# Two feed-forward blocks with the rounded Gelu written by ScalarE, and GpSimd work moved in the last attention layer

## What was changed

In the feed-forward, ScalarE runs Gelu twice on each bank, once into `act_hi` (rounded) and once into `act_full`; VectorE keeps only the subtraction. GpSimd rounds the second weight itself, and adds the output bias to x only after 14 units are split. The split of the second half's norm stands behind units 1 and 2 and not behind units 2 and 4. In layer 3 the cross weights' high parts are made by ScalarE at steps 3, 7 and 11, their low parts by GpSimd a round later than before, and the bias of the first four sequences is added in two pairs, at the ends of rounds 1 and 2, and no longer at once in round 2.

```diff
 feed_forward, gpsimd
             for f in range(FC):
+                pool.tensor_copy(w2_hi[:, f, :], w2[:, f, :]).then_inc(w2_hi_done, 1)
                 pool.wait_ge(w2_hi_done, f + 1)
                 pool.tensor_tensor(w2_lo[:, f, :], ...)
             pool.wait_ge(norm.normed, 4)
+            pool.wait_ge(lo_done, NJ - 2)
             for b in range(0, B, 2):
...
 feed_forward, scalar
-                if j < FC:
-                    act.activation(w2_hi[:, j, :], w2[:, j, :], ACT.Copy).then_inc(w2_hi_done, 1)
                 act.wait_ge(up, j + 1)
+                act.activation(act_hi[:, j // FC, f, :], env.bank[j % 4][:, :], func, bias=b1[:, f:f + 1])
                 wait(act, lo_done, j - 1)
                 act.activation(act_full[:, j % 2, :], env.bank[j % 4][:, :], func, bias=b1[:, f:f + 1])\
...
 feed_forward, vector
-                dve.tensor_copy(act_hi[:, half, f, :], act_full[:, j % 2, :]).then_inc(hi_done, 1)
-                dve.wait_ge(hi_done, j + 1)
                 dve.tensor_tensor(act_lo[:, half, f, :], ...)
-                if j in (AHEAD, AHEAD + 2):
-                    norm.dve_split(dve, 1, [(j - AHEAD) // 2])
+                if j in (AHEAD - 1, AHEAD):
+                    norm.dve_split(dve, 1, [j - AHEAD + 1])
...
 layer3_attentions, gpsimd
             def cross_weights(k):
-                pool.tensor_copy(hi[1][k][:, :, :], raw[1][k]).then_inc(cross_hi, 1)
                 pool.wait_ge(cross_hi, k + 1)
...
-                if r == 2:
-                    whole_bias()
-                    add_bias(0, 4, 0)
...
-                if r < 3:
-                    cross_weights(r)
+                if 1 <= r < 4:
+                    cross_weights(r - 1)
...
+                if r == 1:
+                    whole_bias()
+                if r in (1, 2):
+                    add_bias(*seqs(r - 1), 0)
...
 layer3_attentions, scalar
+                if s in (3, 7, 11):
+                    k = s // 4
+                    act.activation(hi[1][k][:, :, :], raw[1][k], ACT.Copy).then_inc(cross_hi, 1)
...
 layer3_attentions, vector
-                dve.wait_ge(bias_added, 1 if r < 4 else r // 2)
+                dve.wait_ge(bias_added, r // 2 + 1)
```

More of the change, by code:

```diff
@@ L1737, in feed_forward @@
         up, acted = env.sem(name + "_up"), env.sem(name + "_acted")
-        hi_done, lo_done = env.sem(name + "_hi"), env.sem(name + "_lo")
+        lo_done = env.sem(name + "_lo")
         out_up, added = env.sem(name + "_out_up"), env.sem(name + "_added")
```

## What the kernel has to compute

```python
h = layer_norm(x, ln_mlp_scale, ln_mlp_offset)                       # layer 2
x = x + gelu(h @ w_fc1 + b_fc1, approximate=False) @ w_fc2 + b_fc2   # 256 -> 1024 -> 256
# layer 3
x = x + attention(q, k, v of layernorm(x), ltor_mask) @ w_ao + b_ao
x = x + attention(layernorm(x) @ w_q, encoder @ w_kv, cross_mask) @ w_co + b_co
x = x + gelu_tanh(layernorm(x) @ w1 + b1) @ w2 + b2
```

## The kernel as it stood

| what | value |
|---|---|
| time, median of 3 (lowest, highest) | 1011.92 us (1011.62, 1013.49) |
| the profiled execution: its time, its span | 1011.39 us, 1009.6 us |
| busy: PE, VectorE, ScalarE, GpSimd | 93%, 67%, 52%, 40% |
| feed-forward of layer 2, first matmul to last output product | about 725 to 780 us |
| attentions of layer 3 | about 780 to 950 us |
| feed-forward of layer 3 | about 952 us to the end |
| busy in 740 to 750 us: PE, VectorE, GpSimd; mean granted clock | 7.46, 9.86, 10.00 us; 0.83 |
| busy in 800 to 810 us: PE, VectorE, ScalarE, GpSimd | 9.01, 8.87, 8.25, 9.68 us |
| busy in 860 to 870 us: PE, VectorE, ScalarE, GpSimd | 9.69, 9.97, 7.80, 9.27 us |

### Its profile

The page is one execution under the profiler, slowest core; times in us unless marked ns, Lnnn a source line. Parts: engine busy times, 40 slices in busy tenths (PEclk is TensorE's granted clock), DMA queues, the critical chain, the costliest instruction groups (busy, mean ns, idle before and its releaser), DMA issues. The chain is left out here.

```text
span 1009.6 us, 22159 instructions
## 1 busy us (share of the span) xinstructions
PE 935.8 (93%) x7153; PEld 791.7 (78%) x7153; DVE 673.6 (67%) x2252; ACT 523.3 (52%) x1503; POOL 404.6 (40%) x469
## 2 busy tenths in 40 slices
PE   5989988999999999998999999999789889999788
PEld 5746667898989999877989999998568767776568
DVE  3277778556665566575566656657794899999692
ACT  2457755554445554435555454554341668888540
POOL 2188855211332133212023312300370897887570
PEclk9889999999999999999999999999899899999899
DMA  3340003001110011000111000000220000000001
GB/s 118 79 141 2 2 2 105 8 30 39 43 42 10 31 42 42 11 32 12 32 43 43 24 18 10 0 0 1 99 92 1 1 1 2 2 2 2 1 1 43
DMA packets 30582, 30.51 MB, mean 30 GB/s; under 512 B 2955, under 2 KB 29478, under 8 KB 30502
## 3 DMA queue, kind: packets, MB, share of 16 engines
q1 hardware_dynamic: 29158, 28.34, 9.1%
q10 hardware_dynamic: 1344, 1.15, 0.4%
HBM read 28.43 MB, written 1.05 MB: 29 GB/s over the span
## 5 line engine op out<-in xcount | busy, mean ns | idle before, releaser
L1558 ACT ACTIVATE la_probs<-bank,la_nmax 128x129 f32<-128x129 f32 x256 | 92.1, 365 | 225.1 <-DVE la_nmax L1645 225.1
L1655 DVE COPY la_probsT<-bank 128x256 f32<-128x256 f32 x128 | 53.9, 421 | 160.7 <-PE bank L1437 160.7
L1313 POOL CAST la_wo_hi<-la_wo_raw 128x512 fp32r<-128x512 f32 x16 | 9.8, 615 | 321.5 <-PE bank L89 321.3
L87 PE MATMUL bank<-la_wo_hi,la_o_lo 128*128 128x256 f32 x256 | 82.7, 323 | 1.2 <-DVE x L1676 1.2
L1450 PE MATMUL bank<-la_probsT,la_v 128*128 128x128 f32 x512 | 79.4, 278 | 3.2 <-DVE la_o_lo L1671 2.6
L1663 DVE TENSOR_SCALAR la_probs_n<-la_probs,la_rinv 128x129 f32<-128x129 f32 x256 | 78.0, 347 | 4.5
L1415 PE MATMUL bank<-la_kT,la_qT 128*128 128x130 f32 x512 | 79.2, 277 | 1.9 <-ACT la_qT L1541 1.0
L87 PE MATMUL bank<-la_w_hi,ctx_lo 128*128 128x256 f32 x256 | 72.5, 283 | 1.1 <-ACT la_v L1549 1.1
L1415 PEld LDWEIGHTS bank<-la_kT,la_qT 128*128 128x128 f32 x512 | 68.0, 190 | 6.5 <-issue 6.2
L1450 PEld LDWEIGHTS bank<-la_probsT,la_v 128*128 128x128 f32 x512 | 67.0, 191 | 7.2 <-issue 7.0
L88 PE MATMUL bank<-la_w_lo,ctx_hi 128*128 128x256 f32 x256 | 72.2, 282 | 0.0
(11 more groups left out here) (317 smaller groups left out, 2923.2 us busy)
## 6 DMA issues: line engine op xcount, KB each, us to landing
la_w_raw<-in_L_xattn_wq SPq DMA_DIRECT2D x16, 256.0 KB, 2.9
la_w_raw<-in_L_xattn_wk SPq DMA_DIRECT2D x16, 256.0 KB, 3.2
la_w_raw<-in_L_xattn_wv SPq DMA_DIRECT2D x16, 256.0 KB, 3.6
la_wo_raw<-in_L_xattn_wo SPq DMA_DIRECT2D x16, 256.0 KB, 2.7
L_xattn_w_fc<-in_L_xattn_w_fc SPq DMA_DIRECT2D x2, 1024.0 KB, 14.5
L_xattn_w<-in_L_xattn_w SPq DMA_DIRECT2D x2, 1024.0 KB, 9.5
ctx_tok<-in_ctx ACTq DMA_DIRECT2D x1, 1024.0 KB, 8.1
x<-in_x SPq DMA_DIRECT2D x1, 1024.0 KB, 7.3
```

The costliest lines, as they stand in the source:

```text
L87: pe.matmul(out, ll, rh, start=start and k == 0, stop=False)
L1558: ins = act.activation(probs[:, b % 2, h, 0:S + 1], SB[b % 2][:, h * T:h * T + S + 1], ACT.Exp, bias=nmax[:, b % 2, h:h + 1], accum_out=de ...
L1655: dve.tensor_copy(probsT[:, (b - LT) % 2, :], TB[:, 0:2 * S]).then_inc(turned_out, 1)
```

## A guess before measuring

The prediction took VectorE to set the pace in the feed-forward first stages and GpSimd in the attention's first rounds. It summed 1011.9 - 10.0 (feed-forward) - 1.8 (attention) = 1000.1 us, range 996.5 to 1004.5.

## On the chip

The edit saved 0.84% of the run time.

| | before | after |
|---|---|---|
| median of 11 executions (lowest, highest) | 1011.92 us (1011.0, 1017.67) | 1006.5 us (1000.7, 1008.87) |
| ratio, after to before | | 0.9916, 95% interval 0.9891 to 0.9941 |
| profiled execution: time, span | 1011.39, 1009.6 us | 1006.59, 1004.9 us |

The ratio puts the changed kernel at 0.9916 x 1011.92 = 1003.4 us, 8.5 us faster (6.0 to 11.0); the two medians are 5.4 us apart. The changed kernel's executions spread over 8 us; those with a mean granted clock of 0.975 to 0.976 took 1006.5 to 1008.9 us, those with 0.980 to 0.985 took 1000.7 to 1003.5.

A forecast was written before the change was run, and what follows sets the result against it.

The forecast's parts named there:

- the wait at unit 8: First stage of each feed-forward: TensorE waits for the second half's norm, late through VectorE; 7.2 us idle over both blocks.
- 2 x 0.69 = 1.38 us for a unit: First stage of each feed-forward: ScalarE's need per unit after the change, still under TensorE's 1.44 us.
- 5.4 us for a block, 10.0 for both: Feed-forward first stages: without the wait 14 units end near 750.6, not 756.0 us; 10.8 for both blocks, less 0.8.
- the 0.8 us taken off for it: Feed-forward, both blocks: allowance for GpSimd's eight more casts before the output products, estimated to end about a microsecond early.
- the attention gains 1.8 us: First attention rounds: GpSimd sets the pace; three casts of about 0.67 us leave it and the bias is spread.
- The strongest way to be slower: Feed-forward first stage: ScalarE's second Gelu waits for VectorE's subtraction; 6.5 us more a block, about 1023 us; slower: chance 0.03.
- The 30.7 us it set against this: Feed-forward first stage: the length per block before the change, to which falling into step would add 6.5 us.

## Looking back

### Why the prediction was right in the feed-forward and wrong in the attention

The main cause of the gain is that VectorE no longer falls behind TensorE in the first stage of both feed-forward blocks, the 16 units of 128 hidden features by 512 tokens. Before, TensorE waited there 7.5 us over both blocks for results that came late through VectorE; after, it does not, and the stages went from 30.95 and 31.38 us to 25.73 and 25.26. The feed-forward part alone gave a ratio of 0.9859 (0.9833 to 0.9886), the attention part alone 1.0012 (0.9990 to 1.0034). Two moves in the feed-forward part relieve VectorE: its cast goes to ScalarE, and GpSimd's addition of the output bias to x goes behind the stage. How the gain divides between them was not measured.

*VectorE needs 1.65 us for a unit and TensorE 1.44, so VectorE sets the pace, and the wait at unit 8 is where it shows.* Right as to VectorE, and shown: with only the norm's split moved two units earlier and the casts kept, the wait at unit 8, for the norm of the tokens' second half, went and TensorE idled 13.2 us all the same, now 7.6 of them for ScalarE, which itself waited 27.8 us for VectorE. The stages stayed at 30.7 us, the time at a ratio of 0.9982. But 1.65 us is an average over three paces. In the kernel before, a unit took VectorE 1.7 to 2.0 us while GpSimd split weights, 3.1 while GpSimd added the bias to x (743.91 to 750.20 us), and 1.06 with GpSimd idle. The wait for the late norm ended at 742.54 us, before that addition began, so the addition did not cause it; but with the split moved, 2.9 of the 3.9 us of waits in the first block came behind the addition's start. The prediction put the addition's later place at nothing; whether it is a large part of the gain is not shown.

*ScalarE needs 2 x 0.69 = 1.38 us for a unit, just under TensorE's pace.* There was more room: a pass takes 0.69 us, but two follow each other at 0.57 to 0.58 us, so a unit takes about 1.15.

*5.4 us for a block, 10.0 for both after GpSimd's added casts.* The size was near: 5.2 and 6.1 us. In the first block, from unit 2 on, 3.8 us were waits and 1.9 mostly the lower clock after the long wait; 0.5 was lost again at the start, which ran longer at the lower clock in the changed kernel's profile. The second gain is larger since the kernel before had more of that stage's start at the lower clock (a mean of 0.54 in 952 to 958 us, against 0.77 after); against 30.95 to 31.00 us, which that stage took in two other kernels with the old feed-forward, it is 5.7. GpSimd was to finish a microsecond early and finished just as it was needed: its last low part ended at 753.05 + 1.07 = 754.12 us, the first output product began at 754.17, so little of the 0.8 us taken off for it was paid there. A cast and a subtraction took 0.77 + 1.03 = 1.80 us a pair. With the feed-forward part alone, TensorE did wait there, 0.56 us in the first block.

*Three casts leave GpSimd, which is 9.68 us busy in 10, so the attention gains 1.8 us.* This is the step that failed. The attention got 0.96 us longer at full clock (168.28 us with its part of the change, 167.32 without). I took the work off the engine that is busiest and asked neither what the rest of it would wait for nor where it would land. The low parts now wait for ScalarE's copies (0.62 us in round 1), and the bias, earlier by a round, for ScalarE's eviction (0.77 us); the last low part, 1.47 us, lands in round 3, which grows from 9.13 to 10.20. In round 2 GpSimd waits 0.83 us for VectorE, whose normalization of two sequences took 2.40 us beside GpSimd's addition of the bias and 1.32 with the cross weights put back. With the bias alone moved the first five rounds took 49.68 us against 50.09, so the bias is not what costs. With the cross weights put back in the whole change, rounds 1 to 4 took 40.49 us and not 42.68, which is more than the 1.08 that round 0 gains. The cross weights' new places cost this as a whole; no run parts the waits, the slower VectorE and the low part in round 3.

*The strongest way to be slower: ScalarE's second Gelu falls into step with VectorE, 2.33 us a unit.* It did not: a unit took 1.42 us, and ScalarE waited 0.8 us for VectorE's subtraction in 32 units. (The 30.7 us it set against this was 30.95 in the trace.)

The ratio sets the gain at 8.5 us (6.0 to 11.0). The forecast of 11.8 lies outside that interval; the ratio's 1003.4 us lies inside the stated range of 996.5 to 1004.5, but the median of the executions, 1006.5, above it. The stages give 10.4: 11.3 us less in two and 1 us more in the attention. What remains is within the interval, and executions of this one program differ by 8 us with the granted clock. The feed-forward part alone came to 14 us (11.5 to 17), and its interval does not overlap that of the whole change (0.9891 to 0.9941), though the attention part alone costs 0.1%. Measured once more, the whole change gave 0.9910 (0.9884 to 0.9936). Whether the clock's spread makes this gap or the two parts together lose something that neither loses alone is open.

Two things in the Trainium skill bear on this. The Trainium skill, "TensorE: Matmul & The Clock Gate", in "What's actually happening", calls the chip's look at TensorE's activity free-running, not restarted with a kernel. The traces agree so far as the same code ran at a granted clock of 1.00 and 1.00 in one execution and 0.83 and 0.66 in another. The Trainium skill, "GPSIMD Engine Reference", in "Specifications", says that GpSimd's interfaces to SBUF, the on-chip memory, are shared with VectorE, with contention against VectorE instructions that have two inputs there or run in a 2-port mode. The trace agrees: GpSimd's cast of 128x256 took 0.40 us while VectorE worked on statistics and 0.86 beside its subtractions, which have two inputs.

### What to carry to other kernels

Where a wait names one late result, look at what the engine that makes it had in its queue: here moving that result earlier only moved the wait, and relieving the engine removed it. An engine can be relieved by taking work from it or by moving another engine's work that slows it; measure the two apart. An engine's mean time for an instruction can hide paces that differ, here by a factor of three. Work taken off a busy engine gains only if its remaining steps find their inputs ready; place a dependent step by when its new producer delivers and by the slack of the round it lands in. Before crediting a change with a microsecond, compare stages of equal granted clock, and check a stage whose code is the same.

### What the runs showed of the hardware

Unchanged code up to 725 us took 724.99 to 731.51 us in eight profiles, and the same attention code 168.85 and 173.01 us. The granted clock fell in stretches in which TensorE had idle time (busy 8.98 of 10 us in 440 to 450 us, at a mean clock of 0.83, and 14.64 of 20 us in 780 to 800, at 0.91). How long it stays low differs between executions of one program: the mean in 780 to 800 us was 0.74 in one profile and 0.91 in the other.

VectorE and GpSimd slow each other. A subtraction of 128x512 on VectorE took 0.69 us with GpSimd idle, 1.10 beside GpSimd's weight split, and 1.67 beside GpSimd's addition of the bias to x, all in the kernel before; a cast of the same size took 0.42, 0.61 to 0.96, and 1.51. Even a step of 128x2 elements took 1.05 us beside GpSimd's low part where it took 0.19 beside its cast in another kernel.

Two activations of 128x512 on ScalarE, one after the other on the same bank, took 0.69 us each and started 0.57 to 0.58 us apart.
